# Attention with gathered diagonal halves and TensorE's order in a table of 14 turns

## The diff under test

A group's 32 units become 29 exponentials in three kinds. A plain one is a unit as before. A merged one holds the left half of the tile below (of the source tile itself for a = 0) and the right half of the own tile, into which the source tile is merged; a mixed one holds the two other halves, which need no merge. The source tile gets no score buffer any more: TensorE writes it one bank at a time into an accumulator's bank that is idle then (bank 7, bank 6 for the last pair), VectorE merges each bank with one copy_predicated for both halves, and the second bank's product waits for the first merge. The products are issued in the order of a table of 14 turns, each some products and then some values; the buffer of a merged exponential is filled one place ahead of ScalarE's order. ScalarE takes each of the 28 wide ones whole, writing to two slots where needed. The slots of the plain units are six, those of the diagonal ones six. VectorE does the two weight splits of a group one after the other, after its last merge; GpSimd's masking starts when the later of the two special exponentials is done; the queue that stores the accumulators now does so first. The diff, cut to its core:

```diff
-def tiles_of(a):
-
-    masked = [2 * a, 2 * a - 1 if a else 2, 2 * a + 1]
-    return masked + [kt for kt in range(KT) if kt not in masked]
-
-
-UNIT = [(a, kt) for a in range(QP) for kt in tiles_of(a)]
...
+MIXED_AT, MERGED_AT = (8, 13, 17, 22), (7, 12, 18, 23)
+X_BANK = (7, 7, 7, 6)
...
+def exponentials():
+
+    plain = iter([(PLAIN, a, kt) for a in range(QP) for kt in plain_of(a)])
+    special = {j: (kind, a, None) for kind, where in ((MIXED, MIXED_AT), (MERGED, MERGED_AT)) for a, j in enumerate(where)}
+    return [special[j] if j in special else next(plain) for j in range(len(special) + sum(len(plain_of(a)) for a in range(QP)))]
+
+
+EXPS = exponentials()
+NEXP = len(EXPS)
+
+
+TURNS = (((3, 4), ((3, 4, 1), (3, 5, 1), (0, 3))),
+         ((5, 7, (0, 0)), ((0, 2),)),
+         ((6, (0, 1), 8), ((0, 4), (0, 5), (0, 6))),
+         ((9, (1, 0), 10, 12), ((0, 7),)),
+         ((11, (1, 1)), ((1, 0), (1, 4), (1, 5))),
+         ((13, (2, 0), 14, 15), ((1, 6), (0, 0), (0, 1))),
+         ((16, 18), ((1, 2),)),
+         ((17, (2, 1), 19), ((1, 7), (1, 1), (1, 3), (2, 0))),
+         ((20, 21, (3, 0), 23), ((2, 1),)),
+         ((22, (3, 1)), ((2, 2), (2, 4))),
+         ((24, 25), ((2, 7), (2, 5), (2, 6))),
+         ((26, 27), ((2, 3), (3, 0), (3, 1))),
+         ((28, NEXP, NEXP + 1), ((3, 2), (3, 3), (3, 7), (3, 6))),
+         ((NEXP + 2,), ()))
+AHEAD = 3
...
+def issue_order():
+
+    order = [e for products, _ in TURNS for e in products if isinstance(e, int)]
+    order = [e - NEXP for e in order if e >= NEXP] + [e for e in order if e < NEXP]
+    assert sorted(order) == list(range(NEXP)) and order[0:AHEAD] == list(range(AHEAD))
+    return order
+
+
+ISSUE = issue_order()
+ISSUE_NO = {e: i for i, e in enumerate(ISSUE)}
...
 def buffers():
 
-    buf, turn = [], [0, 1, 2]
-    for k in range(UNITS):
-        if k % KT == 3 and k // KT in (1, 3):
-            i, j = (k - 3) % BUFS, (k - 2) % BUFS
-            turn[i], turn[j] = turn[j], turn[i]
-        buf.append(turn[k % BUFS])
+    buf = {}
+    for i, e in enumerate(ISSUE):
+        buf[e] = i if i < BUFS else buf[i - BUFS]
+    assert [buf[NEXP - BUFS + i] for i in range(BUFS)] == list(range(BUFS))
     return buf
 
 
...
+def slots_written(e):
+
+    kind, a, kt = EXPS[e]
+    if kind == PLAIN:
+        return [unit(a, kt)]
+    if a == 0:
+        return [source_of(0), own_of(0)] if kind == MERGED else [own_of(0)]
+    return [below_of(a), own_of(a)]
+
...
+            def probs_of(k0, side0, k1, side1):
+
+                first = (SLOT[k0] * REP * 2 + side0) * P
+                apart_by = (SLOT[k1] * REP * 2 + side1) * P - first
+                flat = prob.rearrange("p c h q -> p (c h q)")[:, first:first + 2 * apart_by]
+                return flat.rearrange("p (s x) -> p s x", s=2)[:, :, 0:REP * QW] \
+                    .rearrange("p s (h y) -> p h s y", y=QW)[:, :, :, 0:P]
+
             act.sem_inc(p_free, UNITS)
             for n in range(NG):
-                for k in EXP_NO:
-                    back, v = tenant_before(k, SLOT)
-                    act.wait_ge(p_free, n * UNITS + (UNITS * (1 - back) + VALUE_NO[v] + 1))
-                    act.wait_ge(s_ready, n * UNITS + (k + 1))
-                    score = ps[:, 2 * BUF[k]:2 * BUF[k] + 2, :]
-                    if k in BY_BANK:
-                        for bank in range(2):
-                            act.wait_ge(merged, n * NMERGE + (MERGED[k] - 1 + bank))
-                            last = nc.scalar.activation(
-                                prob[:, SLOT[k], 2 * bank:2 * bank + 2, :].rearrange("p h q -> p (h q)"), score[:, bank, :],
-                                ACT.Exp, scale=SCALE)
-                        last.then_inc(s_free, 1)
-                        continue
-                    if k in MERGED:
-                        act.wait_ge(merged, n * NMERGE + MERGED[k])
-                    if k == source_of(0):
-                        nc.scalar.activation(prob[:, SLOT[k], :, 0:P],
-                                             score.rearrange("p b (h q) -> p (b h) q", q=QW)[:, :, 0:P], ACT.Exp,
+                for e, (kind, a, kt) in enumerate(EXPS):
+                    for k in slots_written(e):
+                        back, v = tenant_before(k)
+                        act.wait_ge(p_free, n * UNITS + (UNITS * (1 - back) + VALUE_NO[v] + 1))
+                    if kind == MERGED:
+                        act.wait_ge(merged, n * NMERGE + (2 * a + 2))
+                    else:
+                        act.wait_ge(s_ready, n * NEXP + (ISSUE_NO[e] + 1))
+                    score = ps[:, 2 * BUF[e]:2 * BUF[e] + 2, :]
+                    if kind == PLAIN:
+                        nc.scalar.activation(prob[:, SLOT[unit(a, kt)], :, :].rearrange("p h q -> p (h q)"),
+                                             score.rearrange("p b x -> p (b x)"), ACT.Exp, scale=SCALE).then_inc(s_free, 1)
+                    elif kind == MIXED and a == 0:
+                        nc.scalar.activation(prob[:, SLOT[own_of(0)], :, 0:P],
+                                             score.rearrange("p b (h q) -> p (b h) q", q=QW)[:, :, P:QW], ACT.Exp,
                                              scale=SCALE).then_inc(s_free, 1)
                     else:
-                        nc.scalar.activation(prob[:, SLOT[k], :, :].rearrange("p h q -> p (h q)"),
-                                             score.rearrange("p b x -> p (b x)"), ACT.Exp, scale=SCALE).then_inc(s_free, 1)
+                        if kind == MERGED:
+                            halves = probs_of(below_of(a) if a else source_of(0), 0, own_of(a), 1)
+                        else:
+                            halves = probs_of(below_of(a), 1, own_of(a), 0)
+                        nc.scalar.activation(halves, score.rearrange("p b (h s q) -> p (b h) s q", h=2, s=2), ACT.Exp,
+                                             scale=SCALE).then_inc(s_free, 1)
 
...
-            def half_of(k, right, banks):
-                part = slice(P, QW) if right else slice(0, P)
-                return ps[:, 2 * BUF[k] + banks.start:2 * BUF[k] + banks.stop, :] \
-                    .rearrange("p b (h q) -> p (b h) q", q=QW)[:, :, part]
-
-            def merge(into, source, right, keep, banks):
-                heads = 2 * (banks.stop - banks.start)
-                nc.vector.copy_predicated(half_of(into, right, banks),
-                                          keep[:, :].bitcast(I32).unsqueeze(1).to_broadcast([P, heads, P]),
-                                          half_of(source, right, banks)).then_inc(merged, 1)
-
-            def merge_first(g):
-
-                wait_apart(dve, s_free, g * NEXP + (BUFS + EXP_NO[source_of(0)] + 1))
-                wait_apart(dve, s_ready, g * UNITS + (own_of(0) + 1))
+            def merge_pair(g, a):
+
+                sides = slice(0 if a else 1, 2)
                 for bank in range(2):
-                    merge(own_of(0), source_of(0), True, keep_below, slice(bank, bank + 1))
-
-            def merge_pair(g, a):
-
-                wait_apart(dve, s_ready, g * UNITS + (below_of(a) + 1))
-                for bank in range(2):
-                    merge(below_of(a), source_of(a), False, keep_own, slice(bank, bank + 1))
-                wait_apart(dve, s_ready, g * UNITS + (own_of(a) + 1))
-                merge(own_of(a), source_of(a), True, keep_below, slice(0, 2))
+                    if bank == 0:
+                        wait_apart(dve, s_ready, g * NEXP + (ISSUE_NO[MERGED_AT[a]] + 1))
+                    wait_apart(dve, x_ready, g * NMERGE + (2 * a + bank + 1))
+                    into = ps[:, 2 * BUF[MERGED_AT[a]] + bank, :].rearrange("p (h s q) -> p h s q", h=2, s=2)[:, :, sides, :]
+                    source = ps[:, X_BANK[a], :].rearrange("p (h s q) -> p h s q", h=2, s=2)[:, :, sides, :]
+                    mask = keep[:, sides, :].bitcast(I32).unsqueeze(1).to_broadcast([P, 2, sides.stop - sides.start, P])
+                    nc.vector.copy_predicated(into, mask, source).then_inc(merged, 1)
 
...
-            def group(g, s, following, more):
+            def group(g, s, more):
 
                 merge_pair(g, 1)
-                split_part(g, 1)
                 merge_pair(g, 2)
                 acc_out(g, 0)
                 merge_pair(g, 3)
-                if following:
-                    split_part(g + 1, 0)
-                merge_first(g + 1)
+                split_part(g, 0)
+                split_part(g, 1)
                 acc_out(g, 1)
+                merge_pair(g + 1, 0)
                 if more:
                     stage_values(g + 2, s)
 
...
-            def scores(n, s, turn, k):
-
-                if k == 0:
+            def score(s, bank, half, place, qt, tiles, kt):
+
+                r0 = half * HALF
+                return nc.tensor.matmul(
+                    ps[:, bank, :].rearrange("p (h q) -> p h q", h=2)[:, :, place * P:(place + tiles) * P],
```

(169 more changed lines are left out.)

57 lines of the change are left out of this document (31 added, 26 removed).

## The computation

```python
B, L, D, H, HK = 2, 1024, 256, 32, 8          # HD = 8, W = 128
q, k, v = heads(xn @ wq), heads(xn @ wk), heads(xn @ wv)   # k, v repeated 4 times
scores = einsum('bhqd,bhkd->bhqk', q, k) / sqrt(HD)
amask = where((j >= i - W) & (j < i), -1e10, 0.0)          # i query, j key
attn = softmax(scores + amask)
out = einsum('bhqk,bhkd->bqhd', attn, v).reshape(B, L, D) @ wo
```

## Baseline

| what | before |
|---|---|
| median of 3 runs | 982.67 us |
| time of the profiled execution | 982.69 us |
| its span on the core | 981.0 us |
| granted TensorE clock, mean | 0.978 of full speed |
| TensorE busy | 900.6 us (92%) |
| ScalarE busy | 594.4 us (61%) |
| VectorE busy | 462.9 us (47%) |
| GpSimd busy | 317.2 us (32%) |
| full exponentials (line 848) | 384, 360.8 us busy |
| exponentials by bank (line 836) | 128, 69.5 us busy |
| chain that ended last, line 848 | 17% of the span |
| chain that ended last, line 1511 | 11% of the span |

### Its profile

One profiled execution on the slowest core, in us unless ns is written; L12 is line 12 of the kernel. 1 busy time (PEld: TensorE's weight loads), 2 busy tenths in 40 slices (PEclk: granted clock), 3 DMA queues, 4 the chain that ended last, 5 costly groups with the idle time before them and its releaser, 6 DMA issues.

```text
span 981.0 us, 23705 instructions
## 1 busy us (share of the span) xinstructions
PE 900.6 (92%) x7949; PEld 553.7 (56%) x7950; DVE 462.9 (47%) x814; ACT 594.4 (61%) x793; POOL 317.2 (32%) x420
## 2 busy tenths in 40 slices
PE   7859999999999999999987999999999999999994
PEld 5423333333333333333324898988887888888884
DVE  6764443444444334434336667646753443333432
ACT  3579999999999999999984334342212222222221
POOL 6004444443444353444321000000001555444442
PEclk8979999999999999999998999999999999999998
DMA  5254554344555544422112015210007882755521
GB/s 163 82 168 179 192 199 156 145 146 179 188 190 195 187 146 168 133 82 82 29 52 74 27 39 171 77 44 1 22 12 255 254 258 47 202 147 147 151 38 22
DMA packets 42096, 123.81 MB, mean 126 GB/s; under 512 B 7624, under 2 KB 23112, under 8 KB 35904
## 3 DMA queue, kind: packets, MB, share of 16 engines
q1 hardware_dynamic: 30288, 109.50, 32.4%
q0 software_dynamic: 7008, 9.70, 5.7%
q10 hardware_dynamic: 4752, 4.01, 1.3%
HBM read 74.03 MB, written 49.15 MB: 126 GB/s over the span
## 4 chain that ended last, share of the span: by engine, by line
PE 59%; ACT 19%; issue 7%; DVE 4%; DMA 3%; POOL 1%; POOLq 1%; DVEq 0%; ACTq 0%; SPq 0%
ACT arena L848 17%; PE ps L1656 12%; PE ps L1494 11%; PE ps L1511 11%; PE ps L1610 10%; PE ps L1675 6%; PE ps L1623 4%; PE ps L1666 2%; DMA wr_all<-w_scr 2%; PE ps L1561 1%; DVE ps L1014 1%; ACT arena L844 1%; POOL arena L696 1%; PE ps L1579 1%; PE ps L1637 1%
## 5 line engine op out<-in xcount | busy, mean ns | idle before, releaser
L848 ACT ACTIVATE arena<-ps 128x1024 f32<-128x1024 f32 x384 | 360.8, 1042 | 5.8 <-PE ps L1494 1.0
L696 POOL TENSOR_SCALAR_AFFINE_SELECT arena<-arena 128x512 f32<-128x512 f32 x240 | 192.8, 812 | 301.4 <-PE ps L1511 171.4
L1511 PE MATMUL ps<-arena 128*32 128x256 f32 x4096 | 280.9, 388 | 1.4 <-POOL arena L696 0.4
L1494 PE MATMUL ps<-arena 64*128 64x512 bf16 x1024 | 176.2, 388 | 38.6 <-ACT arena L848 14.8
L1511 PEld LDWEIGHTS ps<-arena 128*32 128x32 f32 x4096 | 105.0, 109 | 121.6 <-issue 68.0
L1494 PEld LDWEIGHTS ps<-arena 64*128 64x128 bf16 x1024 | 44.9, 93 | 193.2 <-ACT arena L848 126.7
L1656 PE MATMUL ps<-wr_all,x2T 128*128 x648 | 144.8, 364 | 6.0 <-issue 3.8
L1656 PEld LDWEIGHTS ps<-wr_all,x2T 128*128 128x128 f32 x648 | 105.6, 189 | 28.2 <-issue 13.9
L1610 PE MATMUL ps<-x2T,wr_all 128*128 128x512 f32 x480 | 118.8, 399 | 1.2 <-issue 1.2
L1610 PEld LDWEIGHTS ps<-x2T,wr_all 128*128 128x128 f32 x480 | 89.5, 192 | 19.1 <-issue 1.6
L730 POOL COPY now_from<-slot_from 128x1 int32 (+1 forms) x36 | 10.2, 283 | 250.9 <-issue 232.8
(11 more groups left out here) (185 smaller groups left out, 807.4 us busy)
## 6 DMA issues: line engine op xcount, KB each, us to landing
w_scr<-wr_all SPq DMA_DIRECT2D x24, 1280.0 KB, 5.2
wr_all<-w_scr SPq DMA_DIRECT2D x24, 1280.0 KB, 6.0
raw<-w_experts SPq DMA_DIRECT2D x24, 640.0 KB, 9.2
arena<-q_scr SPq DMA_DIRECT2D x64, 64.0 KB
o_scr<-arena SPq DMA_DIRECT2D x128, 32.0 KB, 1.7
arena<-o_scr SPq DMA_DIRECT2D x16, 256.0 KB, 4.1
raw<-w_shared SPq DMA_DIRECT2D x6, 640.0 KB, 5.9
arena<-q_scr SPq DMA_DIRECT2D x32, 96.0 KB
```

The source lines that it names most:

```text
L696: nc.gpsimd.affine_select(out=dst, in_=src, compare_op=ALU.is_ge if own else ALU.is_gt, fill=0.0, base=0, pattern=[[0, REP], [-1 if own el ...
L848: nc.scalar.activation(prob[:, SLOT[k], :, :].rearrange("p h q -> p (h q)"), score.rearrange("p b x -> p (b x)"), ACT.Exp, scale=SCALE).th ...
L1494: last = nc.tensor.matmul(ps[:, 2 * BUF[k] + half, :], kst[r0:r0 + HALF, s, kt * P:(kt + 1) * P], qst[r0:r0 + HALF, s, :, a * QW:(a + 1) * ...
L1511: last = nc.tensor.matmul(ps[32 * h:32 * h + 32, 6 + qc, a % 2 * QW:(a % 2 + 1) * QW], vst[:, s, kt, :], prob[:, SLOT[k], h, :], start=(no ...
```

## Timing with the edit

New time over old: 0.9834, so faster.

| | before | after |
|---|---|---|
| median | 981.91 us (4 runs, 980.07 to 983.04) | 965.30 us (4 runs, 964.58 to 967.61) |
| span of the profiled execution | 981.0 us | 963.2 us |
| its first exponential | 62.94 us | 60.51 us |
| table load that follows its last exponential | 522.70 us | 504.83 us |
| mean period of a group, second to last | 28.35 us | 27.62 us |

The ratio of the fast runs is 0.9834, with a 95% interval of 0.9816 to 0.9852: 16.6 us faster by the medians. The period is the distance of the one short exponential of a group to that of the next, over 14 groups (94.01 to 490.96 us before, 97.20 to 483.87 us after). In the traces the attention takes 459.8 us before and 444.3 us after, 15.5 us less, and what follows it is as long as before (458.3 and 458.4 us).

The account below looks back on a forecast made before the run. ScalarE's exponentials were taken to bound the attention; at most 0.6 us a group from fewer instructions and 0.5 from less waiting made about 1.0, 16 us over sixteen groups. Forecast 967 us, range 959 to 981.

Parts of the forecast that it names:

- What bounds the stage: Attention stage: ScalarE sets the pace, its longest waits 5.1 us in 200 us; a group of 29 passes in 28.3 us.
- Fewer instructions: ScalarE's exponentials: four instructions fewer a group for as many elements, 0.15 us each, at most 0.6 us a group.
- Waiting: ScalarE's idle time before merged exponentials, 0.7 us a group: issuing their products one step ahead removes 0.5.
- The sum: Sixteen attention groups: together about 1.0 us a group, 16 us in all, near 967 us; faster 0.83.
- TensorE's load: Attention group: TensorE's work, about 25.0 us before and 25.1 after, doesn't stop the gain.
- The way to the other side: Second source halves wait for VectorE's first merges: 1.6 us a group, kernel about 986 us; slower 0.12.

## Afterwards

### Why the prediction was right, and where its terms were off

**What bounds the stage: right before the change, not after it.** The prediction took ScalarE's exponentials as the pace of the 16 attention groups, not TensorE. ScalarE is busy 191.8 of 200 us of the stage before and 191.6 after. But of the chain that ended last ScalarE has 40% before and only 7% after, TensorE 46% and then 60%, and GpSimd's masks and VectorE's merges another 21%. After the change the pace is TensorE's fixed order with the masks and merges that it waits for.

**The main cause.** The kernel went from 981.9 to 965.3 us because of TensorE's new order: ScalarE waits about 0.5 us a group less and works about 0.2 us less. In that order the score product of a merged tile is issued one place ahead of ScalarE's order, so that the chain of product, merge, second source half and second merge (2.84 us) runs while ScalarE works on three other exponentials (2.8 us); without the lead there are two in front (1.8 us), and in the kernel before there was one in front of a chain of 1.10 us. With that lead taken from two of the four merged exponentials of a group the kernel took 993.75 us, and the gaps in front of those two were 1.06 and 1.22 us. So the lead is what lets gathered halves pay: without half of it the gain turns into a loss of 13 us, since the gathered form has a longer chain than the old one.

**Fewer instructions, forecast at up to 0.6 us a group: mis-sized.** It took the 1.09 us of a row of two halves as their cost, against 0.94 for a full one (a row of 4.70 us by five). Each row ends in about 0.11 us that overlap with what follows, and that tail counted whole on the pair and by a fifth on the full one. From start to start an undisturbed pair occupies 0.96 to 0.98 us and a full one 0.92. So four instructions fewer are 0.2 us a group, 3 us in all. Alone they bring nothing: whole exponentials in the old order made the kernel 7.9 us slower (988.65 against 980.73), because a whole one waits for the later merge (a new gap of 0.31 us in the first query pair, and gaps of 0.56 us instead of 0.23 in the others, of which shorter work and waiting behind them gave back all but 0.06). The new order with its merged exponentials taken as halves gave 962.74 us, no different from the change.

**Waiting, forecast to fall by 0.5 of 0.7 us a group: right in its fall, wrong in its stock.** Counted from start to start there were about 1.9 us of waiting a group before, and nearly 1.4 us are left. The stock was larger because the 0.7 us leave out the short exponential's wait, the overlap of about 0.1 us at each gap, and 0.2 us in front of each of three own tiles' exponentials, where the view shows no idle time. The old waits for merges are halved, and nearly half of what is left is new and was not foreseen: 0.55 us in the rows, 0.6 from start to start, where TensorE's values wait for GpSimd's masks, which VectorE's two weight splits, now back to back, slow down. With those splits cut to 8 columns the gap was gone and a group took 27.1 instead of 27.6 us.

**The sum: right by luck at the edges.** The prediction had 1.0 us in each of 16 groups, 16 us. A steady group gained 0.73 us, 10.3 us over the 14 measured. About 5 us more came from the first and the last group: their own 0.7 us each, and 3.6 us that the prediction did not look at. That the total of 16.6 us meets the 16 is luck. In the last group VectorE inverts the denominators of the attention's output in front of the third pair's merges, and ScalarE waits for them. In the timeline before:

```profile
504.32 3.37 DVE L1092 RECIPROCAL arena<-arena 128x256 f32<-128x256 f32 x2 [4.99 <-DMA arena<-o_scr]
...
508.13 1.08 ACT L836 ACTIVATE arena<-ps 128x512 f32<-128x512 f32 x2 [3.07 <-DVE ps L1014]
```

In the timeline after, with the same inversion somewhat earlier against the merges:

```profile
489.10 3.37 DVE L1145 RECIPROCAL arena<-arena 128x256 f32<-128x256 f32 x2 [1.88 <-DMA arena<-o_scr]
...
494.46 1.02 ACT L917 ACTIVATE arena<-ps 128x1024 f32<-128x1024 f32 x1 [1.50 <-DVE ps L1086]
```

That is 1.6 of about 2.1 us at the end. The first group lost 2.7 us against a steady one before and about 1.2 us after, 1.5 us less. No experiment was made on the edges; this is read from the two traces.

**TensorE's load: put too low.** The forecast was 25.0 us of TensorE work a group before and 25.1 after, well under ScalarE. The profile has TensorE busy 186.5 of 200 us before and 189.3 after, 26.4 and 26.1 us a group (the ends of matmuls are modelled, so this is an upper figure). The forecast's own prices, 0.43 us a unit of values, 0.21 one of scores and 0.14 a change, give 25.0 before but 24.1 for 13 runs of each kind; they don't show where the other 1.0 us comes from. At 26.1 us TensorE has no slack against ScalarE's 26.3: it works in order, and 0.36 us of waiting for a mask reached ScalarE as 0.55.

**The way to the other side** was that the second source halves and their merges would cost ScalarE 1.6 us a group. Three of the four merged exponentials do wait, 0.25, 0.4 and 0.27 us from start to start, 0.9 us together. The mechanism is there at little more than half the size; with the lead taken from two of them it was strong enough to make the kernel slower than before.

**What stays open:** how much of the steady gain the longer turns alone bring (fewer changes between products and values), and how much the score buffer that the source tile no longer takes. No run took either apart from the lead, and none gave the old form of the merges a lead.

### What to carry to other kernels

When two halves of work are gathered into one instruction, ask first when its last input is ready: taken whole in the old order, exponentials that saved 0.05 us apiece made the kernel 7.9 us slower by their waiting, and the gain came only in an order that issues the product one buffer earlier. Measure an instruction's work from start to start in an undisturbed run: the length of a row holds a tail of 0.1 us that overlaps with what follows, a row of two can hide the wait of the second (2.22 us where 1.94 would do), and a late start can follow a row with no idle time shown. When waits shrink, look again at the chain that ended last, since another engine may set the pace by then. An engine with slack is no free place: where one of VectorE's weight splits (2.3 us undisturbed) stood in front of a merge ScalarE waited 1.9 us a group there, two splits beside the masks cost it about 0.5, and moving one from the fourth pair's masks to the second's changed the time by nothing that could be measured (964.13 us).

### What the runs showed of the hardware

GpSimd's affine_select of 128 x 512 fp32 takes 0.63 us alone; three in a row take 1.29 us and 2.84 us together for the other two while VectorE casts or subtracts 128 x 1280 fp32 in SBUF. VectorE's cast takes 1.25 us instead of 0.82 when it starts into a mask (307.08 us above, the mask ending at 307.66). In the Trainium skill, "SBUF — State Buffer", § Who interferes with whom, VectorE and GpSimd share a pair of ports that one instruction holds until its end, and a cast in a two-port mode or a tensor_tensor with both inputs in SBUF contends for it. The trace agrees: the first mask ends at 307.66 us, 0.50 us after the subtraction that was running (305.67 to 307.16 us), and the last of the three at 310.66 us, 0.49 us after the next subtraction's end at 310.17.

TensorE's clock fell to half after a pause. With both splits moved ahead of merges TensorE stood idle 1.94 us before 324.67 us, and in the window after it the granted clock was 0.51, that is 1.2 GHz; 24 matmuls of values took 2.71 us there instead of 1.50. The groups before and after it show the same, 1.95 us of idling and then 2.58 and 2.79 us. In the Trainium skill, "TensorE: Matmul & The Clock Gate", § What's actually happening, the throttled clock is the default and activity releases it; the trace agrees, as the clock is 1.00 again from 330 us, after TensorE was busy throughout 326 to 330 us. The stretches (us, busy us and count of PE, PEld, DVE, ACT and POOL, granted clock, DMA share, GB/s):

```profile
322.00:326.00 4.00, 2.06 (x31) 0.64 (x24) 3.27 (x4) 2.11 (x3) 3.14 (x3) 1.00 0.69 254
326.00:329.00 3.00, 3.00 (x28) 1.09 (x28) 0.00 (x0) 2.86 (x3) 1.48 (x3) 0.51 0.95 253
```

So a part of the 34 us by which that run (999.09 us) lies above the change is clock, not waiting. In the change itself no stretch of the attention between 300 and 500 us has a granted clock below 1.00.
